# Turn 3 of a four-layer attention kernel: from step 19 on scores in one PSUM tile, and its twin lent to the max tiles

**Profiler page.** The page is one execution under the profiler, slowest core; times in us unless marked ns, Lnnn a source line. Parts: engine busy times, 40 slices in busy tenths (PEclk is TensorE's granted clock), DMA queues, the critical chain, the costliest instruction groups (busy, mean ns, idle before and its releaser), DMA issues.

```text
span 666.1 us, 14509 instructions; the slowest of 8 cores (663.1 to 666.1 us)
## 1 busy us (share of the span) xinstructions
PE 601.2 (90%) x6169; PEld 244.4 (37%) x6169; DVE 501.7 (75%) x915; ACT 424.5 (64%) x546; POOL 75.9 (11%) x82
## 2 busy tenths in 40 slices
PE   4889899888867888999999999999999999999996
PEld 3545455332322222343343334343333343343322
DVE  3463455687677995789999787999886999999461
ACT  2465455687792334687776667677667777677582
POOL 3000030030060000031000303100301300002000
PEclk9999999899996778999999999999999999999998
DMA  5000042034080000033000003500000700000000
GB/s 159 0 1 0 1 168 85 0 115 138 1 191 1 1 0 1 2 102 94 3 2 6 3 1 76 118 3 4 4 1 18 175 2 3 6 2 2 33 2 31
DMA packets 12548, 26.03 MB, mean 39 GB/s; under 512 B 2980, under 2 KB 3236, under 8 KB 12356
## 3 DMA queue, kind: packets, MB, share of 16 engines
q1 hardware_dynamic: 12196, 25.04, 13.4%
q10 hardware_dynamic: 288, 0.08, 0.1%
HBM read 2.65 MB, written 1.05 MB: 6 GB/s over the span
## 4 chain that ended last, share of the span: by engine, by line
PE 68%; DVE 16%; issue 7%; ACT 5%; POOL 3%; DMA 2%; ACTq 0%; DVEq 0%; POOLq 0%
PE side_ps L499 16%; PE mix_ps L682 14%; PE score_ps L499 13%; DVE row_max L1432 7%; PE mix_ps L653 4%; PE side_ps L429 4%; DVE probs L1565 3%; PE score_ps L614 2%; PE score_ps L618 2%; PE side_ps L438 2%; PE mix_ps L671 2%; PE side_ps L490 2%; PE side_ps L671 2%; ACT probs L1256 1%; PE side_ps L643 1%
## 5 line engine op out<-in xcount | busy, mean ns | idle before, releaser
L1432 DVE TENSOR_REDUCE row_max<-side_ps 128x1 f32<-128x512 f32 x512 | 321.8, 682 | 47.6 <-PE side_ps L499 43.7
L1256 ACT ACTIVATE probs<-score_ps 128x1024 f32<-128x1024 f32 x256 | 249.6, 1022 | 90.7 <-PE score_ps L499 90.4
L499 PE MATMUL side_ps<-k_wide,q_wide 96*32 96x512 bf16 x2048 | 206.3, 392 | 17.4 <-DVE row_max L1432 11.2
L499 PE MATMUL score_ps<-q_wide,k_wide 98*32 98x512 bf16 x2048 | 177.8, 379 | 3.1 <-ACT probs L1256 2.8
L1250 ACT ACTIVATE probs<-probs,row_shift 128x1024 f32<-128x1024 f32 x80 | 91.5, 1145 | 70.3 <-DVE probs L1565 70.2
L682 PE MATMUL mix_ps<-probs,v_pad 128*32 128x512 f32 x1024 | 132.3, 592 | 0.8 <-ACT probs L1256 0.8
L1565 DVE TENSOR_SCALAR_CACHE_REDUCE probs<-score_ps 128x1024 f32<-128x1024 f32 x80 | 96.3, 1217 | 31.1 <-PE score_ps L618 18.7
L499 PEld LDWEIGHTS side_ps<-k_wide,q_wide 96*32 96x32 bf16 x2048 | 54.9, 95 | 143.3 <-DVE row_max L1432 69.2
L499 PEld LDWEIGHTS score_ps<-q_wide,k_wide 98*32 98x32 bf16 x2048 | 55.3, 97 | 78.6 <-issue 31.8
L618 PE MATMUL score_ps<-k_wide,q_wide 128*128 128x512 f32 x128 | 54.9, 514 | 9.8 <-DVE probs L1565 9.7
L682 PEld LDWEIGHTS mix_ps<-probs,v_pad 128*32 128x32 f32 x1024 | 31.2, 110 | 22.9 <-ACT probs L1256 1.7
(11 more groups left out here) (144 smaller groups left out, 425.2 us busy)
## 6 DMA issues: line engine op xcount, KB each, us to landing
q_wide<-q_high SPq DMA_DIRECT2D x20, 256.0 KB
k_wide<-k_high SPq DMA_DIRECT2D x20, 256.0 KB
q_wide<-q_high SPq DMA_DIRECT2D x4, 512.0 KB
k_wide<-k_high SPq DMA_DIRECT2D x4, 512.0 KB
q_wide<-q SPq DMA_DIRECT2D x4, 512.0 KB
k_wide<-k SPq DMA_DIRECT2D x4, 512.0 KB
weights_sb<-weights SPq DMA_DIRECT2D x1, 1168.0 KB, 11.4
x_in<-x SPq DMA_DIRECT2D x2, 512.0 KB, 7.4
```

The source lines that it names most:

```text
L499: ins = pe.matmul(tile[rows, :], left[:, rows], right, start=True, stop=True, tile_position=(0, 32 * strip))
L1256: act.activation(probs[:, n % RING, :], score_ps[n % 2][:, :], ACT.Exp, scale=SCALE[layer]).then_inc(S["probs_ready"], 1)
L1432: vec.tensor_reduce(row_max[s][:, i:i + 1], tile[:, :], AX.X, ALU.max).then_inc(S["max_taken"], 1)
```

**Timings so far.**

| | before |
|---|---|
| median of 3 runs | 668.95 us (668.93 to 671.15) |
| profiled execution: its own time | 667.86 us |
| profiled execution: span of the slowest core | 666.1 us |
| spans of the 8 cores | 663.1 to 666.1 us |
| granted TensorE clock, mean of a core | 0.965 to 0.971 |
| busy: PE, DVE, ACT, POOL | 601.2, 501.7, 424.5, 75.9 us |

**Reference program.**

```python
x = _L0_conv_ref(x, ...)   # group norm, silu, one head, residual
x = _L1_conv_ref(x, ...)   # 4 heads; channel gate in front, sigmoid gate behind
x = _L2_conv_ref(x, ...)   # 8 heads, residual
x = _L3_conv_ref(x, ...)   # group norm, 8 heads, residual

# the heart of layer 1, heads h = 4, dk = 32, N = 1024
att = jax.nn.softmax(jnp.einsum('bhnd,bhdm->bhnm', q, k) * scale, axis=-1)
o = jnp.einsum('bhdn,bhnm->bhdm', v, att).reshape(B, C, H, W)
```

**Patch.** From step 19 of turn 3 on, all scores go to `score_ps[0]`. The scores of step i+1 are made at the second point of step i, behind the max tiles of both points, and wait until VectorE has read the scores of step i. The two banks of `score_ps[1]` are lent to the max tiles from point 36 (step 18), which then have four banks; they are called back in the first step of turn 4. The first scores of turn 4 move in the same way to the second point of step 31. VectorE's line 1565 reads the new place. The amount of work is unchanged.

```diff
+LONE_FROM = (2 * STEPS[1] - LATE_POINTS[1]) // 2 + 2        # 19
...
+        def lone(turn, i):
+            return turn == CROWDED and i >= LONE_FROM
...
+        side += [score_ps[1][:, half] for half in HALVES]
...
-            last_reader, free_at, reserved, clock = [None] * SIDE_BANKS, [0] * SIDE_BANKS, {0, 1}, [0]
+            last_reader, free_at, reserved, clock = [None] * len(side), [0] * len(side), {0, 1, 3, 4}, [0]
...
+            def lend_tile():
+                for i in (3, 4):
+                    reserved.remove(i)
+                    last_reader[i], free_at[i] = ("rows_max_ready", row_tiles_done[0] - 1), clock[0]
+
+            def call_in_tile():
+                for i in (3, 4):
+                    reserved.add(i)
+                    name, n = last_reader[i]
+                    pe.wait_ge(S[name], t[name].value(n))
...
-            def scores(s, layer, i, before, halves=(0, 1), first=None):
+            def scores(s, layer, i, before, halves=(0, 1), first=None, alone=False):
...
-                        pe.wait_ge(S["rows_max_ready"], t["rows_max_ready"].value(row_tiles_done[0] - 1))
+                        pe.wait_ge(S["rows_max_ready"], t["rows_max_ready"].value(row_tiles_done[0] - (0 if alone else 1)))
...
-                tile = score_ps[n % 2]
+                tile = score_ps[0 if alone else n % 2]
...
                     if late:
+                        if point == 2 * (LONE_FROM - 1):
+                            lend_tile()
                         entry.turn()
-                    if j < 2 and not last and not (late and j):
-                        scores(s, layer, i + 1, slot_layer(turn - 1)[1], (0, 1) if late else [j])
-                    elif turn < TURNS - 1 and last and j == (L0_START if layer == 0 else 0):
+                    alone = lone(turn, i + 1)
+                    if j < 2 and not last and not (late and j != alone):
+                        if turn == CROWDED + 1 and i == 0 and j == 0:
+                            call_in_tile()
+                        scores(s, layer, i + 1, slot_layer(turn - 1)[1], (0, 1) if late else [j], alone=alone)
+                    elif turn < TURNS - 1 and last and j == (L0_START if layer == 0 else int(alone)):
                         start(turn + 1, tile_0[0] + STEPS[layer])
...
-                            vec.tensor_scalar(probs[:, n % RING, :], score_ps[n % 2][:, :], -SCALE[0] if layer == 0 else -1.0, None,
+                            vec.tensor_scalar(probs[:, n % RING, :], score_ps[0 if lone(turn, i) else n % 2][:, :], -SCALE[0] if layer == 0 else -1.0, None,
```

More of the change, by code:

```diff
@@ L374, in build @@
         max_at, spread_at = [], []
+        side += [score_ps[1][:, half] for half in HALVES]
         beside_at = {(0, n): tile for n, tile in zip(PROJECTED, [score_ps[0][:, HALVES[0]], score_ps[0][:, HALVES[1]],
-                                                                 score_ps[1][:, HALVES[0]], score_ps[1][:, HALVES[1]], *side])}
+                                                                 score_ps[1][:, HALVES[0]], score_ps[1][:, HALVES[1]], *side[0:2]])}
         block = ctx.enter_context(nc.Block())
@@ L396, in setup @@
                 ins.then_inc(S["beside_full"], 1)
-            last_reader, free_at, reserved, clock = [None] * SIDE_BANKS, [0] * SIDE_BANKS, {0, 1}, [0]
+            last_reader, free_at, reserved, clock = [None] * len(side), [0] * len(side), {0, 1, 3, 4}, [0]
             def take_side(reader, count, hold):
-                i = min((i for i in range(SIDE_BANKS) if i not in reserved), key=lambda i: free_at[i])
+                i = min((i for i in range(len(side)) if i not in reserved), key=lambda i: free_at[i])
                 if last_reader[i]:
@@ L730, in start @@
                     pe.wait_ge(S["rows_landed"], t["rows_landed"].so_far())
-                scores(s, layer, 0, slot_layer(turn - 1)[1], first=first)
+                scores(s, layer, 0, slot_layer(turn - 1)[1], first=first, alone=turn == CROWDED + 1)
             def attention(turn, entry):
```

**Outcome.** Run time stayed within half a per cent, down by 0.3%.

| | before | after |
|---|---|---|
| median of 20 runs each | 669.1 us | 667.42 us |
| ratio, after to before | | 0.997, interval 0.9958 to 0.9982 |
| profiled execution: its own time | 667.86 us | 667.52 us |
| spans of the 8 cores | 663.1 to 666.1 us | 660.6 to 665.7 us |

The account below looks back on a forecast made before the run. VectorE, busy 9.97 us in 10, was the nearest limit, its 6.3 us of max-tile waits the ceiling (0.9%). Terms 0.6 + 0.3 + 0.3, or 1.2 us, off 668.95 gave about 667.8 us, range 664.9 to 670.6.

Parts of the forecast that it names:

- a gain of 1.2 us at the mixes: Around the mixes of turn 3: 0.6 + 0.3 + 0.3 us won, reaching the kernel's end because TensorE is the limit right after.
- VectorE is the nearest limit: From step 18 of turn 3 on, VectorE was taken as the nearest limit, busy 9.97 us in 10.
- it would not starve in ordinary steps: In ordinary steps of turn 3, a 1.15 us score pair hides behind about three reductions of 0.6 us each.
- the mix of step 22: At step 22 of turn 3, with four max tiles, the mix could start 0.6 us before its 222.74.
- the short waits of 0.30 and 0.29 us: Behind a mix, max tiles no longer have a score pair between them, which removes waits of 0.30 and 0.29 us.
- the ceiling of the gain: From 204 to 261 us, VectorE waits 6.3 us for max tiles in 7 waits: at most 0.9% to win.
- the waits behind the mixes of steps 26 and 30: Steps 26 and 30, with three max tiles, start the mix nearly as now, so the waits behind it stay.

**Why the time came out as predicted, and why two of the terms did not.**

The time was forecast at 667.8 us, within half a per cent of before, and came out at 667.42 us, 0.3% or about 2.0 us faster. The total was right; the sum that led to it was not, since it put all of a gain of 1.2 us at the mixes (the 16 matmuls that multiply four finished tiles by the values, every fourth step). There 0.27 us were measured, and two terms that the sum did not have gave 1.59 us. That the two totals lie so close is luck.

**The main cause: in turn 3 VectorE no longer waits for max-tile banks to come round, and the last matmuls of the kernel got the full TensorE clock.** Of the 1.86 us by which the cores of after were faster from step 18 of turn 3 on (means of 16 cores each; a step runs from VectorE's read of one tile of scores to its read of the next), 0.69 us lie in the six steps of turn 3 that are away from a mix, 0.27 us in the steps that hold a mix or follow one, and 0.90 us behind turn 3, at the end. The first is shown to come from the banks. With the order of before and one bank more for the max tiles, those six steps took 18.41 us, as in the changed kernel, where before they took 19.10 us; that kernel was 0.7% faster than before (665.59 us; ratio 0.993, interval 0.9908 to 0.9952). With the new order but only two banks the kernel was 1.4% slower (679 us; ratio 1.0138, interval 1.0106 to 1.017).

**What was right.** The forecast said that VectorE is the nearest limit in this part, that it would not starve in ordinary steps, and that the mix of step 22, the one with four max tiles, would start 0.6 us earlier. It started 2.50 us behind the read of its step instead of 3.09 us. It also said that the short waits of 0.30 and 0.29 us between max tiles behind a mix would go, and they are gone. Steps 18, 19, 22 and 23 together became 1.09 us shorter (8.03 + 8.50 us before, 7.63 + 7.81 us after).

**First step that failed: steps away from a mix were put at no gain.** The forecast read the ceiling of the gain from VectorE's listed waits, 6.3 us in seven waits, and found none in ordinary steps. But a reduction that gets its tile in time starts 0.60 us behind the one ahead of it, although it lasts 0.68 us: two of them overlap. With two banks and TensorE at the low level of its clock the chain of waits ran reduction 0.70, issue 0.04, matmuls 0.62 us and again reduction, so the tiles came just late. The overlap was lost, and that stands under VectorE's busy time: 45.62 us for 81 instructions before, 44.66 us after, over the same 52 us. The loss belongs to the low clock. Where the granted clock was 1.00, as in steps 20 and 24, a step took 2.94 us in both kernels; where it was low, in part or throughout, steps with three max tiles went from 3.16 to 3.23 us down to 2.94 or 3.00 us. The Trainium skill says under "VectorE: DVE Perf Modes", in "The DRAIN you can't avoid", that "A next op that is not held starts earlier" than the end of the pipeline's flush; the trace agrees, with 0.60 us from start to start for 0.68 us of length. It also says under "Perfetto Trace Analysis", in "Identifying Performance Opportunities", that the same gap repeating on the engine that should be saturated can mean too little SBUF or PSUM for the next tile. The 0.22 us that came back in the steps at the low clock, with more PSUM banks, agree with it, though here the timeline lists no gap.

**Second step: the terms at the mixes, put at -1.2 us, measured -0.27 us.** The 0.6 us by which the mix of step 22 starts earlier hardly reached VectorE. From the read of step 22 to the first reduction behind its mix the cores took 6.24 us before and 6.01 us after in the mean (the median cores 6.05 and 5.97 us), because the mix itself became longer: 2.53 us before and 3.16 us after, in cores 1 and 4. The other two terms, 0.3 us each for the short waits, were too small: from the first reduction behind the mixes of steps 18 and 22 to the read of the next step but one, VectorE gained 0.42 and 0.46 us. And the forecast took the waits behind the mixes of steps 26 and 30 as unchanged. Together with the step behind, these pairs became longer, 7.92 to 8.38 us and 7.91 to 8.27 us, which took back 0.82 of the 1.09 us. In the chain the mix of step 26 started 2.50 us behind its read in both kernels, as forecast, but its matmuls lasted until the next max tile 2.52 us before and 3.16 us after, in cores 1 and 4 (the eight matmuls of its second half 1.04 and 1.51 us): more of them ran at the low level of TensorE's clock, 1.2 instead of 2.4 GHz. The mean granted clock of turn 3's part, 0.72 before and 0.70 after, did not rise. What the change gives with its banks it partly takes by its order. With three banks, two score tiles and the old order the pairs at the mixes took 28.86 us, with the new order 30.73 us, and in the changed kernel, with a single score tile and four banks, 32.09 us.

**Third step, not in the sum: the end of the kernel.** In 11 of 16 cores of before the matmuls behind the last exponential ran in part at the low clock and took about 3.6 us, where 2.18 us are enough at the full clock; in none of 16 cores of after. The mean time from the first exponential of turn 4 to the end went from 405.44 to 404.54 us, nearly half of the whole gain, 400 us behind the last changed instruction. That the clock there goes with what turn 3 does is shown by the counts: 11 of 16 with turn 3 as it was, 0 of 16 with the change, 2 of 24 in three other versions of turn 3 (the new order with two banks, and three banks under either order). There is a sign within the same code: all four cores of before whose last step of turn 3 took 3.9 instead of 5.0 us ended at the full clock, of the other twelve one. The granted clock in the traces shows where the low stretch lies. Counted from the first exponential of turn 4, the clock fell at 397.3 to 397.7 us in the 11 cores, just where the last matmuls begin; in the other five cores of before it fell at 402.7 to 404.5 us and in the 16 cores of after at 403.0 to 405.0 us, when those matmuls were done. When turn 5 was made 0.65 us longer, and turn 3 left as it was, the clock fell at 397.4 to 397.6 us in seven of eight cores, so it did not move with the work; those cores still ended at the low clock, and the eighth lost the time elsewhere. So the low stretch goes by turn 3 and not by the end of the program, as far as this one shift shows. What in turn 3 places it is open. The clock's last rise there came 5.1 to 5.4 us ahead of that exponential in the 11 cores, 6.7 to 6.9 us in four of the other five (5.1 us in the fifth), and 4.6 to 4.7 us in 15 of 16 cores of after; a longer shift was not tried.

**What to carry to other kernels.**

When a producer and a consumer share two buffers, compare the consumer's start-to-start time in its fastest run with that in its ordinary steps, and not only its listed waits: a tile that comes just too late can be hidden in busy time. Make that comparison at each level of the producer's clock: two buffers that were enough at the full clock fell short at the low one. Here one bank more, with the order left alone, was worth 0.7%, and the order and single score tile that paid for two banks gave more than half of that back; a spare buffer is best looked for where it leaves the order of the other work alone. A small gain at one place can come with a change of clock at another, so count a gain inside a core, part by part, before naming its cause.

**What the runs showed of the hardware that I had not expected.**

- Reductions of 128x512 from PSUM last 0.68 us, and start 0.60 us apart when their tiles are ready. With two banks they were ready at a granted clock of 1.00 (steps of 2.94 us) and late at 0.50 (3.16 us).
- TensorE's clock in the last 4 us of the kernel depended on the version of a turn 400 us earlier: low in 11 of 16 cores before, in 0 of 16 after, at 1.4 us for each core that has it. In those cores the clock fell 397.3 to 397.7 us behind the first exponential of turn 4, and at 397.4 to 397.6 us when the work in between was made 0.65 us longer.
- With two banks and the scores behind the max tiles, TensorE waited 12.5 us for banks (core 4), seven of the ten steps that do not follow a mix grew by 0.52 to 0.58 us, and the kernel by 1.4%.
